# A layer of two long convolutions and a spiking feed-forward block: convolution tiles prepared one group ahead, and half of the first convolution's tiles loaded into all 128 partitions

## The chip, the cores and the metric

The kernel runs on one core of one Trainium2 chip. The metric is device microseconds of one execution; 903.02 us is the median of three runs before the change (899.63 to 913.30).

## The reference

The input u is 16 sequences of 512 tokens with 256 channels, float32. Cut to what matters:

```python
q, k, v = (einsum('blh,dh->bdl', u, W) + b for each)          # three projections
k = causal_conv(k, k_kernel) + k_D * k                          # 512 taps per channel
kv = k * v
y = (causal_conv(kv, ssm_kernel) + D * kv) * q                  # 512 taps per channel
x = layernorm(u + y @ Wo.T + bo)
h = square(relu(x @ W_fc.T)); z = h @ W_proj.T
x = layernorm(x + spikes(z) / 5)     # five steps of a leaky integrate-and-fire unit
```

Each channel has its own 512 taps. A causal convolution of one channel over all sequences is a product with a 512 x 512 lower-triangular Toeplitz matrix.

## The kernel before, in words

Everything is computed in pairs of f16 numbers (high part and the rest), three matmuls for each product. The execution has a start (loads, scales, splits), a first block over channels and a second block over the 16 sequences (from about 440 us), which the diff does not touch.

The first block goes through 256 channels in NG = 32 groups of G = 8; four groups (GPC) make a chunk of 32 channels, for which the projections are computed together, a quarter of the tokens in each step, one chunk ahead. Step g on TensorE (`step`, L749) is: `project` a quarter of the next chunk into PSUM banks 0 to 3 (96 matmuls, L695), `conv1(g)` (96 matmuls in two halves of four channels, L717), `conv2(g-1)` (96 more). Banks 4, 5 and 6, 7 hold the results of conv1 and conv2, double buffered by group. The projection has one set of banks and waits until the quarter before has been read. In the last four groups there is nothing left to project.

A channel's Toeplitz matrix is held as a *window* tile: partition p holds the channel's taps shifted by p, 512 of them for the high and 512 for the low part, so that a slice of 128 columns is a 128 x 128 block. On the DRAM side 16 shifted copies of all taps (`kpad_dram`, written by `spread`, L320, from `ksplit_dram`, eight groups ahead) serve the loads `load_windows` (L334). The loads fill only the first 64 partitions (first convolution, four DMAs of 256 KB for a group of two halves, 4 KB for a partition) or 32 (second convolution, two DMAs of 256 KB). The rest is made on the chip: `mask` (DVE, L999) zeroes the entries above the diagonal, then partitions 64 to 127 are copies of 0 to 63 moved by 64 columns: for the first convolution by ACT (`copy_windows`, L471; in the last four groups half 1 by DVE, L1007), for the second by DVE, in two steps (32 to 64 partitions, L1016, 64 to 128, L1019). Nothing loads the zeros that a shift brings in: they are set once for each buffer.

Buffers: T[0..3] are two groups' windows of the first convolution, reused by g+2 after each half of conv1(g). The second convolution's windows of a group lie in one of three places (`place_of`, L257): T[4..5], T3 (the space of the last two chunks' q, odd groups below 20), T2 (in the space of u16 once all projections are done, even groups from 28). Up to group 20 and from 28 they are loaded and prepared a group ahead of conv2 (`prepared_ahead`, L263). In groups 21 to 27 only T[4..5] is free, so they are loaded after the conv2 before and prepared in the next step.

DVE's step (L1052) is, in order: `times_q(g-2)` (reads conv2's PSUM, L1049), `windows1(g+1)` (two masks), `windows2(g-1)` in groups 21 to 27 alone, `read_projection` (three reads of PSUM, L981 and twice L984: k into ktmp, v, q), `times_v(g)` (reads conv1's PSUM, L1043: kv = k * v), `windows2(g)` where prepared ahead. ACT's step (L473) is: two copies L471 for windows1(g+1), k's high part (`k_part`, L465), kv's high part (L481). GpSimd's step: k's low part (L600), kv's low part (L607). conv1 of a chunk waits for the chunk's k_lo, conv2(g) for kv_lo(g). SP issues all loads in the order of its program, each behind its wait on a semaphore: `spread(s+8)`, `load_windows` of the first convolution for s+2 (each half after its half of conv1(s)), then the second convolution's for s+1 or s.

Of the kernel before, what the change touches and what calls it, by code (L numbers as in the profile page):

```python
# [5 lines left out]
ALU = mybir.AluOpType  # L6
# [7 lines left out]
P = 128  # L14
# [19 lines left out]
NU = 8  # L34
# [40 lines left out]
def build(nc, uT, u, wcat, wk_n, wv_n, bias, bo, k1, k2, kd1, kd2, woT, wfT, wpT, out):  # L75
# [11 lines left out]
    with ExitStack() as ctx:  # L87
# [32 lines left out]
        def part(kb, dt, pattern=None, **dims):  # L120
# [21 lines left out]
        T3 = qy[:, (NC - 2) * CH * COL:].bitcast(F16).rearrange("p (k c a n) -> p k c a n", k=2, c=HG, a=2)  # L142

# [65 lines left out]
        t_in = [sem(f"t_in{n}") for n in range(10)]  # L209
        t3_zero = sem("t3_zero")  # L210
        t_zero, c1_masked, c2_masked, c1_copied, c2_copied = (
            sem(n) for n in ("t_zero", "c1_masked", "c2_masked", "c1_copied", "c2_copied"))
        c1_copied_dve, c1_half, c2_half, c2_widened = (
            sem(n) for n in ("c1_copied_dve", "c1_half", "c2_half", "c2_widened"))
# [40 lines left out]
        IN_T, IN_T2, IN_T3 = range(3)  # L255

        def place_of(g):  # L257

            if g % 2 and g < NG - 3 * GPC:
                return IN_T3  # L260
            return IN_T2 if g % 2 == 0 and g >= NG - GPC else IN_T

        def prepared_ahead(g):  # L263

            return g <= NG - 3 * GPC or g >= NG - GPC

        def users_of(place, g):

            return [n for n in range(g) if place_of(n) == place]
# [4 lines left out]
        def windows2_of(g, half):  # L274
            return (T[:, 4 + half], T2[:, half], T3[:, half])[place_of(g)]

# [6 lines left out]
        def shifted_quarter(windows):  # L283


            t = windows.rearrange("p c a n -> p (c a) n")
            return t[QP:HP, :, QP:L], t[0:QP, :, 0:L - QP]
# [17 lines left out]
        def _(sp):  # L305
# [16 lines left out]
            def load_windows(conv, half, g):  # L322
# [6 lines left out]
                slot = 4 + 2 * place_of(g) + half if conv else g % 2 * 2 + half  # L329
                windows = windows2_of(g, half) if conv else windows1_of(g, half)  # L330
                parts, pieces = (QP, 1) if conv else (HP, PIECES)
                run, c = row // pieces, HG // pieces
                for n in range(pieces):
                    sp.dma_start(windows[0:parts, n * c:(n + 1) * c].rearrange("p c a n -> p (c a n)"),  # L334
                                 bass.AP(first.tensor, first.offset + n * run,
                                         [[ROWS - parts // NCOPY, NCOPY], [-1, parts // NCOPY], [1, run]])
                                 ).then_inc(t_in[slot], 16)
# [22 lines left out]
            def load_windows2(g):  # L360
                earlier = users_of(place_of(g), g)
                for half in range(2):
                    if earlier:
                        sp.wait_ge(c2_half, 2 * earlier[-1] + half + 1)
# [866 lines left out]
```

## Time and profile before

| | us |
|---|---|
| three runs, median (lowest, highest) | 903.02 (899.63, 913.30) |
| the profiled execution, whole | 905.77 |
| its span, first to last instruction | 904.0 |
| busy in it: PE, DVE, ACT, GpSimd | 754.4, 788.2, 514.6, 416.1 |
| mean granted TensorE clock | 0.936 |

The profile is of one execution. Times are from the start of its span; PE is TensorE's matmuls and PEld its weight loads, DVE is VectorE, ACT ScalarE, POOL GpSimd, SPq SyncE's DMA issues. L numbers are lines of the kernel above. [...] A timeline row merges instructions of one form that follow one another; what stands in brackets is the idle time ahead of it and what released it. The DMA share is the mean busy share of 16 engines.

### The profile page before, as it was taken

What the parts mean: (1) busy time and instruction counts of PE and PEld (TensorE: products, weight loads), DVE (VectorE), ACT (ScalarE), POOL (GpSimd) and SP (SyncE); (2) the same over time, 40 slices, a digit from 0 to 9 for tenths busy, and PEclk for the clock granted to TensorE, in tenths of its full rate; (3) what the DMA queues carried; (4) which work ended last, traced back from release to release, by engine and by line L of the source; (5) the groups of instructions that cost most, each with busy time, mean ns of one, the idle gap of its engine ahead of it and who ended that gap; (6) DMA issues with size and microseconds to landing.
All of it is one profiled execution on the core that took longest, in us unless ns stands there. A gap on an engine that the chain in (4) does not pass through costs nothing.

```text
span 904.0 us, 26640 instructions
## 1 busy us (share of the span) xinstructions
PE 754.4 (83%) x11392; PEld 555.6 (61%) x11392; DVE 788.2 (87%) x1155; ACT 514.6 (57%) x560; POOL 416.1 (46%) x307
## 2 busy tenths in 40 slices
PE   0078898888788887867459999999999999999993
PEld 0078898888788877867435555555545555555541
DVE  6898989898889778689766899999999999999885
ACT  2396766666666576423325665655656555666562
POOL 0352333242233122211337866667876666886542
PEclk9999999999999988867669999999999999999997
DMA  9987878788868665678110011111011111011001
GB/s 342 329 216 188 204 172 196 189 196 193 193 163 202 164 166 118 142 153 216 49 41 6 1 48 46 47 46 43 4 46 46 46 46 46 13 33 47 24 23 47
DMA packets 55422, 101.59 MB, mean 112 GB/s; under 512 B 5664, under 2 KB 41376, under 8 KB 53280
## 3 DMA queue, kind: packets, MB, share of 16 engines
q1 hardware_dynamic: 53952, 97.94, 41.7%
q10 hardware_dynamic: 1376, 2.23, 0.7%
q8 instruction: 79, 1.29, 0.6%
q14 instruction: 15, 0.12, 0.1%
HBM read 89.92 MB, written 27.01 MB: 129 GB/s over the span
## 4 chain that ended last, share of the span: by engine, by line
PE 41%; DVE 27%; POOL 15%; issue 10%; DMA 4%; ACT 1%; SPq 1%; POOLq 0%; DVEq 0%; ACTq 0%
PE ps L717 15%; PE ps L695 14%; POOL arena L641 13%; DVE arena L1163 7%; PE ps L811 5%; PE ps L818 4%; DMA arena<-kpad_dram 3%; DVE arena L1016 2%; DVE u_maxima L912 2%; DVE arena L1120 2%; DVE arena L1160 2%; DVE arena L1139 2%; PE ps L792 2%; DVE arena L1145 1%; DVE arena L965 1%
## 5 line engine op out<-in xcount | busy, mean ns | idle before, releaser
L471 ACT ACTIVATE arena<-arena 64x3584 f16<-64x3584 f16 x60 | 188.5, 3181 | 105.8 <-DVE arena L999 105.8
L695 PE MATMUL ps<-arena 128*128 128x96 f16 x3072 | 149.3, 214 | 63.8 <-DVE arena L965 51.1
L717 PE MATMUL ps<-arena 128*128 128x32 f16 (+3 forms) x5184 | 154.3, 184 | 47.3 <-DVE arena L1019 23.6
L641 POOL TENSOR_TENSOR arena<-arena 128x512 f16<-128x512 f32 x128 | 178.9, 1428 | 14.6 <-ACT arena L523 14.2
L695 PEld LDWEIGHTS ps<-arena 128*128 128x128 f16 x3072 | 143.9, 103 | 65.9 <-issue 61.7
L717 PEld LDWEIGHTS ps<-arena 128*128 128x128 f16 x5184 | 149.8, 99 | 50.3 <-issue 48.5
L818 PE MATMUL ps<-arena 128*128 128x512 f16 x768 | 173.2, 379 | 2.8 <-POOL arena L641 2.8
L811 PE MATMUL ps<-arena 128*128 128x512 f16 x768 | 170.8, 379 | 0.9 <-issue 0.9
L600 POOL TENSOR_TENSOR arena<-arena 128x512 f16<-128x512 f32 x32 | 51.3, 1605 | 230.6 <-ACT arena L465 230.6
L1152 DVE TENSOR_TENSOR arena<-arena 128x512 f32<-128x512 f32 x128 | 137.7, 1129 | 10.4 <-POOL arena L641 9.0
L519 ACT ACTIVATE arena<-ps,read_factor 128x512 f32<-128x512 f32 x128 | 87.9, 687 | 78.2 <-PE ps L811 61.3
L818 PEld LDWEIGHTS ps<-arena 128*128 128x128 f16 x768 | 73.9, 98 | 90.6 <-POOL arena L641 9.6
L811 PEld LDWEIGHTS ps<-arena 128*128 128x128 f16 x768 | 74.4, 98 | 86.8 <-issue 1.4
L1163 DVE SCALAR_TENSOR_TENSOR arena<-ps,stair_at,arena 128x512 bf16<-128x512 f32 x128 | 96.1, 751 | 4.5
L523 ACT ACTIVATE arena<-arena 128x512 f16<-128x512 f32 x128 | 79.3, 623 | 29.3 <-DVE arena L1152 28.2
L507 ACT ACTIVATE arena<-arena 128x256 f32<-128x256 f32 x128 | 66.3, 589 | 39.2 <-DVE arena L1131 38.7
L645 POOL TENSOR_TENSOR arena<-arena,eps 128x4 f32<-128x4 f32 x32 | 11.6, 364 | 139.8 <-DVE arena L1125 139.8
L607 POOL TENSOR_TENSOR arena<-arena 128x512 f16<-128x512 f32 x32 | 52.7, 1647 | 36.8 <-ACT arena L481 36.8
L999 DVE TENSOR_TENSOR arena<-arena 64x512 f16<-64x512 f16 (+1 forms) x108 | 51.3, 504 | 18.8 <-DMA arena<-kpad_dram 18.5
L792 PE MATMUL ps<-arena 128*128 128x256 f32 x256 | 60.9, 393 | 1.2 <-ACT arena L500 1.2
L1019 DVE COPY arena<-arena 64x3584 f16<-64x3584 f16 x44 | 58.4, 1365 | 0.7
L792 PEld LDWEIGHTS ps<-arena 128*128 128x128 f32 x256 | 50.7, 199 | 10.2 <-issue 1.6
(104 smaller groups left out, 843.2 us busy)
## 6 DMA issues: line engine op xcount, KB each, us to landing
arena<-kpad_dram SPq DMA_DIRECT2D x172, 256.0 KB, 5.1
kpad_dram<-ksplit_dram SPq DMA_DIRECT2D x64, 256.0 KB, 5.7
qy<-in_uT SPq DMA_DIRECT2D x8, 1024.0 KB, 17.3
arena<-in_u SPq DMA_DIRECT2D x16, 512.0 KB, 4.1
out<-arena SPq DMA_DIRECT2D x16, 512.0 KB, 3.1
qy<-kpad_dram SPq DMA_DIRECT2D x20, 256.0 KB, 6.0
arena<-in_k SPq DMA_DIRECT2D x2, 512.0 KB, 4.9
ksplit_dram<-arena ACTq DMA_DIRECT2D x2, 512.0 KB, 3.8
```

The lines of the kernel that those rows point to most:

```text
L471: nc.scalar.activation(*shifted(windows1_of(s, half)), ACT.Copy).then_inc(c1_copied, 1)
L507: last = nc.scalar.activation(dst[:, j], src[:, j], ACT.Identity, bias=neg_mean[:, half, j:j + 1], scale=inv_root[:, half, j:j + 1])
L519: nc.scalar.activation(relu_h[:, f], PH[:, f % 2], ACT.Relu, scale=read_factor[:, 4:5]).then_inc(relu_ready, 1)
L523: nc.scalar.activation(h16[:, 0, f], h_square[:, f % 4], ACT.Copy).then_inc(h_hi, 1)
L641: nc.gpsimd.tensor_tensor(h16[:, 1, f], h_square[:, f % 4], h16[:, 0, f], ALU.subtract).then_inc(h_lo, 1)
L695: last = nc.tensor.matmul(o, u16[:, x, t, tok:tok + P], wcur[:, r, w, t], start=(k == 0), stop=(k == 3 * DT - 1))
L717: last = nc.tensor.matmul(out[:, ch * COL + delta * B:(ch + 1) * COL], win[:, delta * P:(delta + 1) * P], data(xp, ch)[:, 0:cols], start=( ...
L792: last = nc.tensor.matmul(PW[:, j // 2, (j % 2) * D:(j % 2 + 1) * D], yT[:, t, j * P:(j + 1) * P], wo[:, t], start=(t == 0), stop=(t == DT ...
L811: last = nc.tensor.matmul(PH[:, f % 2], wf16[:, w, t, f * P:(f + 1) * P], x16[:, r, x, t], start=(k == 0), stop=(k == 3 * DT - 1))
L818: return nc.tensor.matmul(PD[:, t], wp16[:, w, f, t * P:(t + 1) * P], h16[:, h, f], start=first, stop=last)
L1152: nc.vector.tensor_tensor(h_square[:, f % 4], relu_h[:, f], relu_h[:, f], ALU.mult).then_inc(square_ready, 1)
L1163: ins = nc.vector.scalar_tensor_tensor(c, y, stair_at[:, n:n + 1], c, ALU.is_gt, ALU.add)
```

## The change

The second convolution's windows get half-slots of their own (`slot_of`): BASE (T[4..5]), QUERY (T3, now to group 19 and its half 1 to group 23), TOKENS (T4, the first quarter of u16, free once the last chunk's first quarter is projected, groups 24 and 26) and LATE (T2, groups 28 and 30). Groups 20 to 23 rotate over three half-slots. All are prepared in step g; half 1 of groups 21 to 23 is loaded in its own step, the others a step ahead. Half 0 of the first convolution is loaded into 128 partitions (512 KB a DMA instead of 256) and masked there, and is copied no more; half 1 stays as it was and is copied by ACT. windows1 is masked two groups ahead (g+2) instead of one. Of the second convolution's 64-partition copies ACT does half 0 and DVE half 1. DVE's step is now times_v(g), read_projection, times_q(g-1), windows2(g), windows1(g+2); ACT's: kv's high part, k's high part, copy of windows2(g) half 0, copy of windows1(g+2) half 1; GpSimd's: kv's low part first. ACT's loop over groups is unrolled. The core of the diff:

```diff
+        T4 = u16[:, :, :, 0:TOK // GPC].rearrange("p k t (c n) -> p k t c n", n=L)
...
+        BASE, LATE, QUERY, TOKENS = range(4)
+        QUERY_UNTIL = NG - 3 * GPC
+        TOKENS_FROM = NG - 2 * GPC
+        def slot_of(g, half):
+            if g >= TOKENS_FROM:
+                return ((LATE if g >= NG - GPC else TOKENS, half) if g % 2 == 0 else (BASE, half))
+            if g < QUERY_UNTIL:
+                return (QUERY, half) if g % 2 else (BASE, half)
+            three = ((BASE, 0), (BASE, 1), (QUERY, 1))
+            return three[(2 * (g - QUERY_UNTIL) + half) % 3]
+        SLOTS = [(place, half) for place in range(4) for half in range(2)]
+        USES = {slot: [(g, h) for g in range(NG) for h in range(2) if slot_of(g, h) == slot] for slot in SLOTS}
+        def use_before(g, half):
+            uses = USES[slot_of(g, half)]
+            n = uses.index((g, half))
+            return uses[n - 1] if n else None
...
+            place, nth = slot_of(g, half)
+            if place == TOKENS:
+                return T4[:, nth].rearrange("p t (c a) n -> p t (c a) n", a=2)
+            t = (T[:, 4 + nth], T2[:, nth], T3[:, nth])[place]
+            return t.rearrange("p (t c) a n -> p t (c a) n", t=2)
...
+        def widened(windows, n):
+            return windows[n:2 * n, :, :, n:L], windows[0:n, :, :, 0:L - n]
...
+                run, c = row // PIECES, HG // PIECES
+                if conv:
+                    place, nth = slot_of(g, half)
+                    for n in range(PIECES if place == TOKENS else 1):
+                        windows, size = windows2_of(g, half)[0:QP], run
+                        if place == TOKENS:
+                            windows = windows[:, n].rearrange("p c n -> p (c n)")
+                        else:
+                            windows, size = windows.rearrange("p t c n -> p (t c n)"), row
+                        sp.dma_start(windows, bass.AP(first.tensor, first.offset + n * run,
+                                                      [[ROWS - QP // NCOPY, NCOPY], [-1, QP // NCOPY], [1, size]])
+                                     ).then_inc(t2_in[2 * place + nth], 16)
+                else:
+                    parts = HP if half else P
+                    for n in range(PIECES):
+                        sp.dma_start(windows1_of(g, half)[0:parts, n * c:(n + 1) * c].rearrange("p c a n -> p (c a n)"),
+                                     bass.AP(first.tensor, first.offset + n * run,
+                                             [[ROWS - parts // NCOPY, NCOPY], [-1, parts // NCOPY], [1, run]])
+                                     ).then_inc(t_in[g % 2 * 2 + half], 16)
...
+            def load_windows2(g, half):
+                if use_before(g, half):
+                    g0, h0 = use_before(g, half)
+                    sp.wait_ge(c2_half, 2 * g0 + h0 + 1)
+                elif slot_of(g, half)[0] == QUERY:
+                    sp.wait_ge(u_lo, NU - len(POOL_PIECES))
+                    sp.wait_ge(u_lo_pool, len(POOL_PIECES))
+                elif slot_of(g, half)[0] == TOKENS:
+                    sp.wait_ge(proj, GPC * (NC - 1) + 1)
+                elif slot_of(g, half)[0] == LATE:
+                    sp.wait_ge(proj, GPC * NC)
+                    sp.wait_ge(c2_half, 2 * (NG - GPC - 2) + 2)
+                load_windows(1, half, g)
+            def loaded_at(g, half):
+                if use_before(g, half):
+                    return max(g - 1, use_before(g, half)[0] + 1)
+                return 0 if slot_of(g, half)[0] == QUERY else TOKENS_FROM if slot_of(g, half)[0] == TOKENS else g - 1
...
+                second = [(g, half) for g in range(1, NG) for half in range(2) if loaded_at(g, half) == s]
+                for g, half in second:
+                    if not use_before(g, half) and slot_of(g, half)[0] != LATE:
+                        load_windows2(g, half)
                 if s + 2 < NG:
                     for half in range(2):
                         sp.wait_ge(c1_half, 2 * s + half + 1)
                         load_windows(0, half, s + 2)
-                if not prepared_ahead(s):
-                    load_windows2(s)
-                if s and s + 1 < NG and prepared_ahead(s + 1):
-                    if s == NG - GPC - 1:
-                        sp.wait_ge(proj, GPC * NC)
-                    load_windows2(s + 1)
...
-            def copy_windows(s, g, half):
-                act.wait_ge(c1_masked, 2 * g + half + 1)
-                nc.scalar.activation(*shifted(windows1_of(s, half)), ACT.Copy).then_inc(c1_copied, 1)
-            def step(s, base, more):
-                if not (isinstance(base, int) and base + s == NG - 1):
-                    copy_windows(s + 1, base + s + 1, 0)
-                    if not (isinstance(base, int) and base + s + 1 >= NG - GPC):
-                        copy_windows(s + 1, base + s + 1, 1)
-                if more:
-                    k_part(s % GPC, (s // GPC + 1) % 2, base + s + GPC)
-                act.wait_ge(kv_ready, base + s + 1)
+            def copy_windows1(s, g):
+                act.wait_ge(c1_masked, 2 * g + 2)
+                nc.scalar.activation(*shifted(windows1_of(s, 1)), ACT.Copy).then_inc(c1_copied, 1)
+            def copy_windows2(g):
+                act.wait_ge(c2_widened, 2 * g + 1)
+                nc.scalar.activation(*widened(windows2_of(g, 0), HP), ACT.Copy).then_inc(c2_copied, 1)
+            def step(s, g, more):
+                act.wait_ge(kv_ready, g + 1)
                 nc.scalar.activation(kv16[:, s % 2, 0], vbuf[:, s // GPC, group_of(s):group_of(s) + GC], ACT.Copy
                                      ).then_inc(kv_hi, 1)
+                if more:
+                    k_part(s % GPC, (s // GPC + 1) % 2, g + GPC)
+                copy_windows2(g)
+                if g + 2 < NG:
+                    copy_windows1(s + 2, g + 2)
             act.wait_ge(ksplit_out, 32)
             act.wait_ge(w_lo, 1)
             for quarter in range(GPC):
                 k_part(quarter, 0, quarter)
-                if quarter < 2:
-                    copy_windows(0, 0, quarter)
-            with act.Fori(0, NC // 2 - 1) as pair:
-                for s in range(PAIR):
-                    step(s, pair * PAIR, True)
-            for s in range(PAIR):
-                step(s, NG - PAIR, s < GPC)
+                if quarter == 1:
+                    copy_windows1(0, 0)
+            copy_windows1(1, 1)
+            for g in range(NG):
+                step(g % PAIR, g, g < NG - GPC)
...
             def step(s, base, more):
-                if more:
-                    k_part(s % GPC, (s // GPC + 1) % 2, base + s + GPC)
                 pool.wait_ge(kv_hi, base + s + 1)
                 nc.gpsimd.tensor_tensor(kv16[:, s % 2, 1], vbuf[:, s // GPC, group_of(s):group_of(s) + GC],
                                         kv16[:, s % 2, 0], ALU.subtract).then_inc(kv_lo, 1)
+                if more:
+                    k_part(s % GPC, (s // GPC + 1) % 2, base + s + GPC)
...
-                    if conv == 0 and isinstance(nth, int) and nth > NG - GPC:
-                        pe.wait_ge(*((c1_copied_dve, nth - (NG - GPC)) if half else (c1_copied, nth + NG - GPC)))
+                    if conv == 0:
+                        pe.wait_ge(*((c1_copied, nth) if half else (c1_masked, 2 * nth - 1)))
                     else:
-                        pe.wait_ge((c1_copied, c2_copied)[conv], 2 * nth + half - 1)
+                        pe.wait_ge((c2_copied_dve if half else c2_copied), nth)
...
+                if conv:
+                    tri, all_taps = windows2_of(g, half)[0:QP, :, :, 0:QP], causal[0:QP, 0:QP]
+                    all_taps = all_taps.unsqueeze(1).unsqueeze(1).to_broadcast([QP, 2, HG, QP])
+                else:
+                    n = HP if half else P
+                    tri = windows1_of(s, half)[0:n].rearrange("p c a n -> p (c a) n")[:, :, 0:n]
+                    all_taps = causal[0:n, 0:n].unsqueeze(1).to_broadcast([n, 2 * HG, n])
+                nc.vector.tensor_tensor(tri, tri, all_taps, ALU.mult).then_inc((c1_masked, c2_masked)[conv], 1)
             def windows1(s, g):
                 for half in range(2):
                     mask(0, s, g, half)
-                if isinstance(g, int) and g >= NG - GPC:
-                    dve.wait_ge(c1_masked, 2 * g + 2)
-                    nc.vector.tensor_copy(*shifted(windows1_of(s, 1))).then_inc(c1_copied_dve, 1)
             def windows2(g):
-                for half in range(2):
-                    mask(1, g, g, half)
-                for half in range(2):
+                if g == 1:
+                    dve.wait_ge(t3_zero, 2)
+                if g == TOKENS_FROM:
+                    nc.vector.memset(T4[HP:P].rearrange("p k t x n -> p (k t) x n")[:, :, :, 0:HP], 0.0).then_inc(t4_zero, 1)
+                    nc.vector.memset(T4[QP:HP].rearrange("p k t x n -> p (k t) x n")[:, :, :, 0:QP], 0.0).then_inc(t4_zero, 1)
+                    dve.wait_ge(t4_zero, 2)
+                def widen(half):
                     dve.wait_ge(c2_masked, 2 * g + half + 1)
-                    nc.vector.tensor_copy(*shifted_quarter(windows2_of(g, half))).then_inc(c2_widened, 1)
-                for half in range(2):
+                    nc.vector.tensor_copy(*widened(windows2_of(g, half), QP)).then_inc(c2_widened, 1)
+                def copy(half):
                     dve.wait_ge(c2_widened, 2 * g + half + 1)
-                    nc.vector.tensor_copy(*shifted(windows2_of(g, half))).then_inc(c2_copied, 1)
+                    nc.vector.tensor_copy(*widened(windows2_of(g, half), HP)).then_inc(c2_copied_dve, 1)
+                if QUERY_UNTIL < g < TOKENS_FROM:
+                    for half in range(2):
+                        mask(1, g, g, half)
+                        widen(half)
+                    copy(1)
...
             def step(s, base, more, chunk, first=False):
                 g = base + s
-                if not (first and s < 2):
-                    times_q((s - 2) % PAIR, g - 2)
-                if not (isinstance(base, int) and g == NG - 1):
-                    windows1((s + 1) % PAIR, g + 1)
-                if g and not prepared_ahead(g - 1):
-                    windows2(g - 1)
+                times_v(s, g, base + (s // GPC + 1) * GPC)
                 if more:
                     if s % GPC == 0 and not (first and s == 0):
                         dve.wait_ge(kv_lo, g)
                     read_projection(s % GPC, (s // GPC + 1) % 2, g + GPC, chunk + s // GPC + 1)
-                times_v(s, g, base + (s // GPC + 1) * GPC)
-                if prepared_ahead(g):
-                    if g == 1:
-                        dve.wait_ge(t3_zero, 2)
-                    windows2(g)
+                if g:
+                    times_q((s - 1) % PAIR, g - 1)
+                windows2(g)
+                if g + 2 < NG:
+                    windows1((s + 2) % PAIR, g + 2)
```

## Rows read from the trace of the kernel before

**Rows 1.** The page: busy time and share of each engine; TensorE's granted clock in 40 slices
```profile
PE 754.4 (83%) x11392; PEld 555.6 (61%) x11392; DVE 788.2 (87%) x1155; ACT 514.6 (57%) x560; POOL 416.1 (46%) x307
...
PEclk9999999999999988867669999999999999999997
```

**Rows 2.** Busy times by stage, columns in the first line
```profile
core 0: us, PE busy (x) PEld busy (x) DVE busy (x) ACT busy (x) POOL busy (x), PEclk, DMA share, GB/s
76.07:303.47 227.40, 197.25 (x5735) 194.14 (x5733) 204.59 (x260) 151.76 (x83) 68.84 (x40) 0.93 0.81 191
303.47:402.80 99.33, 76.58 (x2170) 75.09 (x2166) 78.83 (x106) 53.86 (x30) 19.68 (x16) 0.84 0.65 148
402.80:430.20 27.40, 21.32 (x654) 20.87 (x650) 26.95 (x31) 8.27 (x5) 5.73 (x3) 0.76 0.74 192
```

**Rows 3.** Waits: engine, line, releaser; us in total, times, longest
```profile
ACT arena L471 <- DVE arena L999: 105.8, 31, 7.2
...
PE ps L717 <- DVE arena L1019: 23.6, 6, 6.8
```

**Rows 4.** Timeline of one group: start, us, engine, line, operation, count [idle before]
```profile
275.23 0.74 DVE L981 SCALAR_TENSOR_TENSOR arena<-ps,read_factor,arena 128x512 f32<-128x512 f32 x1
...
275.89 0.67 DVE L984 TENSOR_TENSOR arena<-ps,arena 128x512 f32<-128x512 f32 x1
276.49 0.67 DVE L984 TENSOR_TENSOR qy<-ps,arena 128x512 f32<-128x512 f32 x1
277.09 0.73 DVE L1043 SCALAR_TENSOR_TENSOR arena<-ps,read_factor,arena 128x512 f32<-128x512 f32 x1
277.74 0.47 DVE L999 TENSOR_TENSOR arena<-arena 32x256 f16<-32x256 f16 x2
278.25 2.22 DVE L1016 COPY arena<-arena 32x3840 f16<-32x3840 f16 x2
...
280.50 2.09 DVE L1019 COPY arena<-arena 64x3584 f16<-64x3584 f16 x2
...
281.30 0.63 ACT L465 ACTIVATE arena<-arena 128x512 f16<-128x512 f32 x1
...
282.01 1.71 POOL L600 TENSOR_TENSOR arena<-arena 128x512 f16<-128x512 f32 x1 [9.09 <-ACT arena L465]
282.62 0.75 DVE L1049 SCALAR_TENSOR_TENSOR qy<-ps,read_factor,qy 128x512 f32<-128x512 f32 x1
283.29 2.02 DVE L999 TENSOR_TENSOR arena<-arena 64x512 f16<-64x512 f16 x2
283.68 1.34 POOL L607 TENSOR_TENSOR arena<-arena 128x512 f16<-128x512 f32 x1
284.03 6.27 ACT L471 ACTIVATE arena<-arena 64x3584 f16<-64x3584 f16 x2 [1.58 <-DVE arena L999]
```

**Rows 5.** Timeline of PE in groups 1 and 2
```profile
88.14 4.24 PE L695 MATMUL ps<-arena 128*128 128x96 f16 x96
92.21 2.65 PE L717 MATMUL ps<-arena 128*128 128x64 f16 x96
```

**Rows 6.** Timeline: a pair of DVE copies beside GpSimd
```profile
269.85 4.01 DVE L1019 COPY qy<-qy 64x3584 f16<-64x3584 f16 x2
...
270.91 2.00 POOL L607 TENSOR_TENSOR arena<-arena 128x512 f16<-128x512 f32 x1
```

**Rows 7.** DMA queues, 18 to 36 us: totals
```profile
DMA packets 2192, 7.22 MB, mean 401 GB/s; under 512 B 145, under 2 KB 261, under 8 KB 2192
```

**Rows 8.** Busy times of two microseconds, columns as in rows 2
```profile
366.00:368.00 2.00, 2.00 (x52) 2.00 (x50) 0.75 (x2) 0.83 (x1) 0.00 (x0) 1.00 1.12 229
```

**Rows 9.** The page: DMA issues, count, KB of one, us to landing (median)
```profile
arena<-kpad_dram SPq DMA_DIRECT2D x172, 256.0 KB, 5.1
```

**Rows 10.** The chain that ended last, 310 to 330 us: start, us, what
```profile
312.85 6.68 DMA arena<-kpad_dram
```

**Rows 11.** Timeline of PE from 430 to 442 us
```profile
435.81 3.66 PE L717 MATMUL ps<-arena 128*128 128x64 f16 x96 [6.83 <-DVE arena L1019]
```

More of the change, by code:

```diff
@@ L328, in load_windows @@
                     sp.wait_ge(kpad_out[g % NKP], 32 * (g // NKP + 1))
[L329 to L337, printed above, removed]
+                run, c = row // PIECES, HG // PIECES
[17 more added lines that the diff above has]
+                                     ).then_inc(t_in[g % 2 * 2 + half], 16)
             def load_w(chunk, r):
@@ L381, in _ @@
                         load_windows(0, half, s + 2)
-                if not prepared_ahead(s):
-                    load_windows2(s)
-                if s and s + 1 < NG and prepared_ahead(s + 1):
-                    if s == NG - GPC - 1:
-                        sp.wait_ge(proj, GPC * NC)
-                    load_windows2(s + 1)
+                for g, half in second:
+                    if use_before(g, half) or slot_of(g, half)[0] == LATE:
+                        load_windows2(g, half)
                 if s == NG - 3:
@@ L1004, in windows1 @@
                     mask(0, s, g, half)
-                if isinstance(g, int) and g >= NG - GPC:
-                    dve.wait_ge(c1_masked, 2 * g + 2)
-                    nc.vector.tensor_copy(*shifted(windows1_of(s, 1))).then_inc(c1_copied_dve, 1)
             def windows2(g):
-                for half in range(2):
-                    mask(1, g, g, half)
-                for half in range(2):
+                if g == 1:
[5 more added lines that the diff above has]
+                def widen(half):
                     dve.wait_ge(c2_masked, 2 * g + half + 1)
-                    nc.vector.tensor_copy(*shifted_quarter(windows2_of(g, half))).then_inc(c2_widened, 1)
-                for half in range(2):
+                    nc.vector.tensor_copy(*widened(windows2_of(g, half), QP)).then_inc(c2_widened, 1)
+                def copy(half):
                     dve.wait_ge(c2_widened, 2 * g + half + 1)
-                    nc.vector.tensor_copy(*shifted(windows2_of(g, half))).then_inc(c2_copied, 1)
+                    nc.vector.tensor_copy(*widened(windows2_of(g, half), HP)).then_inc(c2_copied_dve, 1)
[4 more added lines that the diff above has]
+                    copy(1)
+                else:
+                    for half in range(2):
+                        mask(1, g, g, half)
+                    for half in range(2):
+                        widen(half)
+                    copy(1)
             dve.wait_ge(id_done, 2)
@@ L1033, in _ @@
             read_projection(GPC - 1, 0, GPC - 1, 0, PAS[(GPC - 1) % 2])
+            windows1(1, 1)
             dve.wait_ge(u_lo, NU - len(POOL_PIECES))
```

52 lines of the change are left out of this document (14 added, 38 removed).

## The prediction, made before the changed kernel was run

> **What bounds the kernel now.** I began with the busy shares and the slices of the page [rows 1]: no engine is full over the span, and the behaviour falls into two parts. From 440 us on (the second block: output projection, norms, feed-forward) the diff touches nothing; all that follows is about the first part, the 32 channel groups. Then the same stretches by stage [rows 2], cut where the first convolution's PSUM is read (L1043) for groups 0, 20 and 28 and last for group 31. Groups 0 to 19 take 227.40 us, 11.37 each, with DVE 90% busy, PE 87% and DMA 0.81; groups 20 to 27 take 99.33 us, 12.42 each, with nothing full; the last three intervals 27.40 us, 9.13 each, DVE 98% busy. Then the waits [rows 3]: ACT stands 105.8 us before its shifted copies (L471) for DVE's masks, and PE 23.6 us for DVE's copies of the second convolution's tiles. Last, the timeline of one group [rows 4], whose DVE row is nearly gapless from 277.09 to 285.2.
>
> Without interference a group costs DVE: times_v 0.65 (start to start, 277.09 to 277.74), two small masks 0.50, two 32-partition widenings 2.25, two 64-partition copies 2.12, times_q 0.67, two 64-partition masks 0.74, the projection's three reads 0.66 + 0.60 + 0.60 = 1.86: 8.8 us in all. PE needs 4.1 for the projection of one quarter and 2 x 2.5 for the two convolutions, 9.1 us [rows 5]. Measured is 11.37, for two reasons. First, two GpSimd operations fall on DVE's f16 copies: one pair of copies took 4.01 beside L607 (itself 2.00 instead of 1.34) against 2.09 without [rows 4, 6], and a pair of masks 2.02 instead of 0.74. That is 1.2 to 1.9 us a group. Second, windows1(g+1) is masked in group g, then ACT copies its two halves one after the other (6.27 us, [rows 4]), and only then can conv1(g+1) finish, so PE waits and DVE waits for PE. In groups 21 to 27 the second convolution's windows are loaded only when the buffer comes free, in the group itself: 6.68 us of DMA stand alone in the chain [rows 10].
>
> **Part by part.** Let t be the end of conv1(g) on PE.
>
> *Copies.* The first convolution's half 0 arrives complete in 128 partitions: one of ACT's two L471 copies goes (3.19 us). ACT takes in its place one of DVE's two L1019 copies, so ACT keeps two copies of 3.1 to 3.2 plus kv_hi and k_hi, 7.6 us a group, and DVE drops 1.06: 8.8 to 7.75 us. The mask of 128 partitions instead of 64 has the same 512 elements in a partition; I take the same 0.37 us (bounds 0.37 and twice that).
>
> *Order on DVE.* times_v(g) from t+0.15, three projection reads to t+2.7; times_q(g-1), whose conv2 ended at t+2.5, to t+3.4; masks to 3.9, widening 0 to 5.0, widening 1 to 6.1, copy to 7.2, masks of windows1(g+2) to 7.9. ACT: copy of windows2 half 0 from 5.1 to 8.3, copy of windows1(g+2) half 1 to 11.4. That last one is not needed until conv1(g+2), more than a group later: the 6.27 us chain is off the path. kv_hi(g+1) is queued on ACT behind it and starts some 2 us after times_v(g+1) instead of at once; conv2(g+1) comes a whole group later, so nothing waits, but GpSimd's two operations land at about 2.6 to 5.2 of their group. The PSUM reads cover only the part to 3.4; the second operation meets masks and widening. I charge DVE 1.2 of interference (bounds 0 and 1.9): 7.75 + 1.2 = 9.0 us.
>
> *PE.* conv2(g-1) ends at t+2.5, the projection may overwrite its banks when the reads are over, t+2.75; project to 6.9, conv1(g+1) to 9.4. So PE sets 9.4 us a group at full clock. conv2(g) needs ACT's copy, 8.3 to 9.4: just in time. With waits of about 0.3 us the granted clock should stay at its upper level; before, it fell to the lower one (half) after longer waits: 0.93 in the mean of groups 0 to 19 and 0.84 in the next eight [rows 2], and one convolution took 3.66 behind a wait of 6.83 against 2.65 [rows 5, 11].
>
> *DMA.* The 64-partition loads of windows run with the engines fully busy at 229 GB/s, and over groups 0 to 19 191 GB/s at a share of 0.81 make 236 when full [rows 2, 8]; the stretch near the start that is mostly input loads, in pieces of the same 4 KB but into 128 partitions, runs at 401 GB/s [rows 7]. Half 0 of conv1 doubles from 0.52 to 1.05 MB a group. At 401 GB/s it takes 2.6 us, today's 0.52 MB at 236 take 2.2: +0.4. At the old rate for all the bytes it would be 4.4, +2.2. I take +0.4 (bounds 0, the two rates' full difference, and +2.2), since the row with 128 partitions is the nearer in shape: DMA goes from 0.81 x 11.37 = 9.2 to 9.6 us a group, just above PE's cycle, and each load of windows1 is issued 7 us before its mask. The number of issues on SP stays 8 a group.
> [...]
>
> All three resources now sit at 9.0 to 9.6 us in a loop with small waits. I take 9.8 a group (bounds 9.4, PE alone, and 10.7, what today's DVE work of 8.8 comes to with 1.9 of interference).
>
> *Groups 20 to 27.* Groups 21, 22 and 23 share three half-slots, so their half 1 is loaded in their own group, at t+1.3 behind the windows1 loads; landing is 5.1 us after issue [rows 9], t+6.4, where DVE wants it at 5.0. Mask, widening, copy and masks1 then end at 9.6, at the limit: 10.4 us each. The other five are loaded a group ahead (two into the finished quarter of u16, after two memsets of 0.5 + 0.3): 9.8. Sum 5 x 9.8 + 3 x 10.4 = 80.2 against 99.33.
>
> *Groups 28 to 31.* Without projections PE needs only 5.0, and a new ring decides: times_q(g-1) 0.7, masks 0.5, widening 1.1, ACT's copy 3.2 (it was 1.06 on DVE), conv2(g) 2.5, and 0.5 for handing over: 8.5. PE idles 3.5 us in it, and conv2 after such a wait takes 3.66 [rows 11], so up to 9.7. From L1043 of group 28 to the last L1049 were 37.75 us (402.80 to 440.55: conv2 ends at 439.47 [rows 11], and 1.1 for the last read); now 2.5 + 4 x 8.5 to 9.7 + 0.75 = 37.3 to 42.0. I take +3.
>
> *Start.* windows1(1) is masked before L1043 in both kernels; 0. ACT's unrolled loop: 0 too, it has 1.8 us of idle time in each group (9.4 - 7.6).
>
> *Sum* against the profiled execution, 905.8 us (span 904.0): 20 x (11.37 - 9.8) = -31.4; 99.3 - 80.2 = -19.1; tail +3.0; together -47.5, 858.3. As a share, 0.948. The profiled execution is 2.8 above the median of 903.02, so I predict 0.948 x 903 = 856 us.
>
> **The rivals.**
> *The interference stays and grows.* ACT's late kv_hi puts both GpSimd operations on the widenings; these slip, ACT's copy slips, conv2 starts late, PE idles and its clock falls. For it: the pair at 4.01 [rows 6]. Against it: DVE has 1.6 us to spare (9.4 - 7.8). Then 10.7 a group: 28 x 0.9 = 25 more, 881. [...]
> *The 128-partition loads bring no rate.* Then 9.2 + 2.2 = 11.4 us of DMA a group to group 23; 24 to 27, without spreads, 9.8. For it: the source rows are the overlapping, unaligned rows of kpad_dram in both, only the destination differs. Gain: 0 + 4 x 1.0 + 4 x 2.6 - 3 = 11: about 892.
> *Slower.* The same price, and the loads cannot queue seamlessly, since each starts only when conv1 or conv2 frees its buffer: the 2.2 us a group in which DMA rests today (11.37 - 9.2) remain. This decides once half 1 of windows1(g+2) lands later than its mask at t+7.2. Then 13.6 a group for 24 groups, 20 x 2.2 + 4 x 1.2 = 49 more, less 7 from the rest: some 945. Against it: the slack between landing (t+5.5) and mask is 1.7 us, and the loads are a group ahead.
> *Better.* No interference and a quiet tail: 9.4 a group and no tail cost, 28 x 0.4 + 3 = 14 less, 842.
>
> **How the numbers follow.** Forecast 0.60 (own range 847 to 873), stays-and-grows 0.17, no rate 0.09, slower 0.05, better 0.09. The range 842 to 884 leaves out the no-rate and slower cases. A measurement tells about 2% from no change, that is 885 and 921: faster 0.85, same 0.10, slower 0.05.
>
> **What would show it.** Right: L1043 some 9.8 us apart in groups 0 to 19, granted clock near 1.0 there, DMA share above 0.9 at 260 GB/s or more, ACT's copy of windows1 without wait for masks, no DMA wait over 2 us before masks in groups 24 to 27. Wrong: DMA at 1.0 and about 236 GB/s with DVE waiting for it (no rate); pairs of widenings at 3 to 4 us and L1043 10.7 apart (interference). Wrong too if the last four groups come out far from 9 us each.

## The result, and the profile after

The changed kernel takes 971.34 us (median of four runs, 963.66 to 974.87) against 907.4 (median of four) for the one before on the same chip: 1.072 times, 95% interval 1.066 to 1.077. It is slower; 856 was forecast. The profiled execution has a span of 966.5. The page (busy time, and the granted clock in 40 slices) answers to [rows 1]:

```profile
PE 774.6 (80%) x11392; PEld 574.4 (59%) x11392; DVE 733.8 (76%) x1121; ACT 531.9 (55%) x564; POOL 395.1 (41%) x307
...
PEclk9998798897888888977776999999999999999997
```

PE's work is the same 11392 matmuls, DVE has 54 us less to do, and nobody is busier in share. By stage, cut at the read of conv1 (now L1095) of groups 0, 20, 28 and 31 as in [rows 2] (span, busy PE, PEld, DVE, ACT, POOL, granted clock, DMA share, GB/s):

```profile
78.60:351.85 273.25, 210.79 (x5671) 207.01 (x5672) 167.38 (x240) 152.61 (x81) 47.88 (x40) 0.85 0.85 195
351.85:458.05 106.20, 81.68 (x2263) 79.89 (x2259) 69.53 (x100) 58.54 (x32) 20.04 (x16) 0.86 0.82 179
458.05:491.20 33.15, 18.00 (x557) 17.45 (x555) 20.75 (x26) 20.01 (x9) 3.48 (x3) 0.76 0.90 208
```

Groups 0 to 19 come 13.66 us apart instead of 11.37: 45.9 us of the loss. Groups 20 to 27 cost 6.9 more, the last three intervals 5.8, the time ahead of group 0 another 2.5. Of the 45.9, 28.2 are idle time of PE that the profile puts down to "issue" (next lines), 13.5 are the same matmuls taking longer at a lower clock, and 4.1 are PE's waits for DVE's reads of PSUM. The DMA engines, at a share of 0.85 in a stage 20% longer, are busy 11.6 us a group instead of 9.2, and the rate when full is 195 / 0.85 = 229 GB/s, where it was 236: the 128-partition loads brought bytes and no rate. The clock fell from 0.93 to 0.85.

Where PE waits in groups 0 to 19 (releaser; us in total, times, longest):

```profile
PE ps L749 <- issue: 34.2, 15, 4.0
PE ps L728 <- issue: 24.0, 12, 3.8
PE ps L728 <- DVE qy L1018: 4.1, 8, 2.7
```

The same for the kernel before:

```profile
PE ps L717 <- issue: 20.4, 16, 2.4
PE ps L695 <- issue: 9.6, 10, 2.1
```

and DVE in the changed kernel:

```profile
DVE arena L1095 <- PE ps L749: 66.1, 20, 7.6
DVE arena L1038 <- DMA arena<-kpad_dram: 20.6, 14, 2.6
DVE qy L1101 <- PE ps L749: 19.1, 11, 3.4
```

DVE waits 85 us for PE and 21 for tiles. PE waits 58 us for nothing that the profile shows, in pieces up to 4 us. The chain of waits over this stage, by line, for the kernel before and then the changed one:

```profile
by line: PE ps L717 46.9%; PE ps L695 39.9%; issue 13.3%
```

```profile
by line: PE ps L728 35.8%; PE ps L749 34.0%; issue 23.6%; DVE arena L1015 2.4%; DVE qy L1018 2.0%; DVE arena L1018 2.0%; DVE arena L1095 0.2%
```

These lines say what the prediction did not read: in the kernel before the whole chain of groups 0 to 19 was PE's, 13.3% of it such issue time (30 us). DVE was 90% busy, waited 20 us for PE (10.9 of them before L1043), and did not set the end.

The timeline of PE in the changed kernel shows where it stands still:

```profile
137.39 4.82 PE L728 MATMUL ps<-arena 128*128 128x96 f16 x72 [3.17 <-issue]
142.05 5.23 PE L749 MATMUL ps<-arena 128*128 128x64 f16 x192
147.41 4.25 PE L728 MATMUL ps<-arena 128*128 128x96 f16 x96
151.50 0.75 PE L749 MATMUL ps<-arena 128*128 128x64 f16 x23
156.25 2.83 PE L749 MATMUL ps<-arena 128*128 128x16 f16 x73 [4.00 <-issue]
158.94 3.53 PE L749 MATMUL ps<-arena,qy 128*128 128x64 f16 x96
162.32 3.81 PE L728 MATMUL ps<-arena 128*128 128x96 f16 x86
169.30 0.96 PE L728 MATMUL ps<-arena 128*128 128x96 f16 x10 [3.16 <-issue]
170.06 5.80 PE L749 MATMUL ps<-arena 128*128 128x64 f16 x192
176.15 2.41 PE L728 MATMUL ps<-arena 128*128 128x96 f16 x53 [0.28 <-DVE qy L1018]
180.85 2.00 PE L728 MATMUL ps<-arena 128*128 128x96 f16 x43 [2.29 <-issue]
182.69 2.34 PE L749 MATMUL ps<-arena 128*128 128x64 f16 x84
188.26 0.46 PE L749 MATMUL ps<-arena 128*128 128x64 f16 x12 [3.23 <-issue]
```

The rows at 137.39, 169.30 and 180.85 begin in the middle of the projection's 96 matmuls, those at 156.25 and 188.26 in the middle of a half of conv1; no wait of the program stands there. Count the matmuls from one standstill to the next: 72 + 192 + 96 + 23 = 383, then 73 + 96 + 86 = 255, 10 + 192 + 53 = 255, 43 + 84 = 127. They are 3, 2, 2 and 1 times 127.5, to half a matmul. The groups have 288, so this is no property of a group. It holds for every standstill of 0.5 us or more in groups 0 to 19, in the kernel before and in each run below that has any: from one to the next it is 127 or 128 matmuls, or a multiple (254 to 256, 382 or 383, 510 or 511, and so on). The queue that carries instructions, in the same stage, with the window loads' landing times below it (KB of one, us from issue):

```profile
q8 instruction: 45, 0.74, 1.3%
...
arena<-kpad_dram SPq DMA_DIRECT2D x41, 512.0 KB, 6.6
arena<-kpad_dram SPq DMA_DIRECT2D x61, 256.0 KB, 7.8
```

45 packets for 11343 matmuls and weight loads (the stage's PE and PEld counts): one for 252, that is for 126 matmuls. So PE seems to stand still where its next block of instructions has not arrived, and behind a standstill the granted clock is at times lower: the 72 matmuls behind 3.17 us of waiting took 4.82 us, 67 ns each at a mean granted clock of 0.65, against 44 in the row of 96 at 147.41, at 1.00; it is 0.50 from 156.25 to 159.10, behind 4.00 us, and 1.00 from 180.85 to 182.85, behind 2.29. That it is the instructions is inferred from count and queue, and no trace shows it directly; that traffic makes it longer is tested below.

### The profile page after: what moved, and what is told of

It is laid out like the page before. It is cut to its first block, busy times and chain, and to the rows that moved or that the text cites. A ratio compares the mean times of both kernels' runs of the same rounds, so it can differ in the third digit from the quotient of the medians.

```text
span 966.5 us, 26537 instructions
## 1 busy us (share of the span) xinstructions
PE 774.6 (80%) x11392; PEld 574.4 (59%) x11392; DVE 733.8 (76%) x1121; ACT 531.9 (55%) x564; POOL 395.1 (41%) x307
## 4 chain that ended last, share of the span: by engine, by line
PE 41%; DVE 21%; issue 16%; POOL 15%; DMA 3%; ACT 2%; SPq 1%; POOLq 0%; DVEq 0%; ACTq 0%
PE ps L749 15%; PE ps L728 14%; POOL arena L674 12%; DVE arena L1209 7%; PE ps L844 5%; PE ps L851 4%; DVE arena L1166 2%; DVE arena L1206 2%; PE ps L825 2%; DVE arena L1185 2%; DVE arena L1191 1%; DVE arena L1015 1%; DMA arena<-kpad_dram 1%; POOL arena L681 1%; ACT arena L507 1%
## 5 line engine op out<-in xcount | busy, mean ns | idle before, releaser
L728 PE MATMUL ps<-arena 128*128 128x96 f16 x3072 | 158.7, 219 | 88.6 <-DVE arena L998 51.1
L749 PE MATMUL ps<-arena 128*128 128x64 f16 (+2 forms) x5088 | 161.0, 188 | 70.2 <-issue 58.1
L728 PEld LDWEIGHTS ps<-arena 128*128 128x128 f16 x3072 | 152.4, 106 | 92.2 <-issue 82.2
L749 PEld LDWEIGHTS ps<-arena 128*128 128x128 f16 x5088 | 156.6, 102 | 73.3 <-issue 71.5
L674 POOL TENSOR_TENSOR arena<-arena 128x512 f16<-128x512 f32 x128 | 178.8, 1429 | 14.6 <-ACT arena L556 14.1
L638 POOL TENSOR_TENSOR arena<-arena 128x512 f16<-128x512 f32 x32 | 38.1, 1189 | 346.5 <-ACT arena L511 346.5
L502 ACT ACTIVATE arena<-arena 64x3584 f16<-64x3584 f16 x32 | 102.1, 3190 | 49.7 <-DVE arena L1038 49.2
L851 PEld LDWEIGHTS ps<-arena 128*128 128x128 f16 x768 | 73.9, 98 | 90.5 <-POOL arena L674 9.6
L844 PEld LDWEIGHTS ps<-arena 128*128 128x128 f16 x768 | 74.4, 98 | 86.9 <-issue 1.4
L507 ACT ACTIVATE arena<-arena 64x3584 f16<-64x3584 f16 x21 | 67.0, 3190 | 66.4 <-DVE arena L1054 66.4
L1038 DVE TENSOR_TENSOR arena<-arena 128x1024 f16<-128x1024 f16 (+2 forms) x106 | 57.5, 565 | 40.6 <-DMA arena<-kpad_dram 39.7
L1095 DVE SCALAR_TENSOR_TENSOR arena<-ps,read_factor,arena 128x512 f32<-128x512 f32 x32 | 24.0, 749 | 78.1 <-PE ps L749 78.0
L507 ACT ACTIVATE qy<-qy 64x3584 f16<-64x3584 f16 x11 | 35.1, 3191 | 42.2 <-DVE qy L1054 42.2
```

Of the source, the lines that this page charges most:

```text
L502: nc.scalar.activation(*shifted(windows1_of(s, 1)), ACT.Copy).then_inc(c1_copied, 1)
L507: nc.scalar.activation(*widened(windows2_of(g, 0), HP), ACT.Copy).then_inc(c2_copied, 1)
L674: nc.gpsimd.tensor_tensor(h16[:, 1, f], h_square[:, f % 4], h16[:, 0, f], ALU.subtract).then_inc(h_lo, 1)
L728: last = nc.tensor.matmul(o, u16[:, x, t, tok:tok + P], wcur[:, r, w, t], start=(k == 0), stop=(k == 3 * DT - 1))
L749: last = nc.tensor.matmul(out[:, ch * COL + delta * B:(ch + 1) * COL], win[:, delta * P:(delta + 1) * P], data(xp, ch)[:, 0:cols], start=( ...
L844: last = nc.tensor.matmul(PH[:, f % 2], wf16[:, w, t, f * P:(f + 1) * P], x16[:, r, x, t], start=(k == 0), stop=(k == 3 * DT - 1))
```

## The experiments

Theory 1: the changed kernel is slow since its additional DMA traffic makes PE's instructions late. Theory 2: tiles land late where they are needed. Theory 3: the new order of DVE, ACT and GpSimd is slow. Names beginning with a_ are built on the changed kernel, b_ on the one before.

**Without the first convolution's loads.** The loads of groups 2 to 31 are left out; the tiles of groups 0 and 1 serve all others, and DVE's masks wait for no later load (the results are wrong by it).

```diff
                         sp.wait_ge(c1_half, 2 * s + half + 1)
-                        load_windows(0, half, s + 2)
+                        if half == 0:
+                            sp.wait_ge(kpad_out[(s + 2) % NKP], ...)
```

> The changed kernel with the loads of the first convolution's windows left out from group 2 on (the tiles of groups 0 and 1 are used again; masks, copies, all other transfers and all instructions of PE stay). 1.5 MB of 2.6 MB a group are gone. Theory 1 (PE's sequencer stalls, put down to issue in the middle of a run of matmuls without a wait, are instructions that arrive late behind the window traffic): the stalls nearly vanish, groups 0 to 19 come 9.4 to 10 us apart instead of 13.7, whole time 850 to 870. Theory 2 (the windows land late and DVE's masks wait): the same spacing, but PE's issue stalls stay at 2 to 4 us where they were. Theory 3 (the new order of DVE, ACT and GpSimd is itself a slow ring): spacing stays above 12 us, whole time above 930.

> The kernel before with the same loads left out (1 MB of 2.1 MB a group). Theory 1: PE was the bound before too, with 1.3 to 2.5 us of issue stalls a group; they go, and spacing falls from 11.4 to 10.0 to 10.7, where DVE's 8.8 us and the interference with GpSimd bound it; whole time 860 to 880. If DVE had been the bound before, as the prediction had it: spacing stays at 11 or more in groups 0 to 19 and the time falls only by the loads that groups 21 to 27 wait for.

One run each: 873.3 and 866.2. The stages of a_no1, and the first of b_no1:

```profile
76.21:281.69 205.48, 186.42 (x5671) 183.96 (x5672) 195.00 (x239) 148.63 (x81) 67.94 (x40) 0.98 0.37 106
281.69:366.31 84.62, 72.31 (x2214) 71.47 (x2211) 80.30 (x101) 61.31 (x33) 23.78 (x16) 0.95 0.26 72
366.31:395.87 29.56, 18.75 (x611) 18.55 (x609) 20.88 (x27) 19.22 (x9) 3.49 (x3) 0.85 0.47 140
```

```profile
76.40:278.76 202.36, 187.20 (x5742) 185.22 (x5739) 198.22 (x259) 150.56 (x82) 66.90 (x40) 0.97 0.38 109
```

PE's waits in a_no1 in that stage:

```profile
PE ps L729 <- DVE qy L1019: 11.1, 16, 2.7
PE ps L750 <- POOL arena L634: 4.7, 5, 1.1
PE ps L750 <- ACT arena L508: 2.9, 4, 0.7
```

No issue time is left before PE's matmuls, with the same instructions and positions; in b_no1 1.1 us remain of 30. Spacing falls to 10.27 and 10.12, the clock rises to 0.98 and 0.97. Theory 1 holds as far as "traffic": PE's standstills come with it, before as after. Theory 3 falls. Theory 2 is not excluded by this pair, since late tiles are gone here too, but in the changed kernel's groups 0 to 19 PE waits 58.2 us for "issue" and only 4.1 for another engine, so tiles that land late at DVE (20.6 us) hardly reach PE. Where the forecast had 9.8, the ring of engines gives 10.27, and without this traffic the changed order is no faster than the old one. DVE is then 95% busy (a_no1) and 98% (b_no1): it is the next bound.

**One part undone, one part alone.** a_64 loads half 0 into 64 partitions again; ACT copies both halves, DVE makes both copies of the second convolution. b_128 is the kernel before with half 0 in 128 partitions and without its copy.

```diff
-                    parts = HP if half else P
+                    parts = HP
```

```diff
-                parts, pieces = (QP, 1) if conv else (HP, PIECES)
+                parts, pieces = (QP, 1) if conv else (HP if half else P, PIECES)
```

Both diffs are cut to the loading; the copies, the mask's size and the waits follow it.

> The changed kernel with one part undone: half 0 of the first convolution is loaded into 64 partitions again and ACT copies both halves; DVE makes both copies of the second convolution. Slots a group ahead and the order of the PSUM reads stay. Theory 1 and 2: traffic back at 2.1 MB a group; faster than the kernel before, 0.95 to 0.99 of it. Theory 3: slower than before, ratio 1.03 or more.

> The kernel before with this part alone: half 0 of the first convolution in 128 partitions, its copy on ACT gone, all else as before. Theory 1 and 2: slower than before by most of what the change loses, ratio 1.03 to 1.07, with PE's issue stalls longer (theory 1) or DVE's masks waiting for DMA (theory 2). Theory 3: no slower, 0.98 to 1.01, since a 3.2 us copy is gone.

a_64: 915.92, ratio to before 1.008 (1.004 to 1.012). b_128: 971.20, ratio 1.068 (1.064 to 1.072). The one loading edit makes the whole loss; slots and order alone gain nothing (a_64 has the old work of DVE and ACT, so it does not test the relief of these engines). PE's waits of b_128 in groups 0 to 19, and those of a_64:

```profile
PE ps L693 <- issue: 34.9, 15, 4.2
PE ps L716 <- issue: 34.3, 15, 4.0
```

```profile
PE ps L744 <- issue: 13.0, 14, 1.9
PE ps L744 <- POOL arena L628: 12.3, 5, 3.2
PE ps L723 <- DVE qy L1013: 10.2, 13, 2.7
PE ps L723 <- issue: 8.6, 6, 2.0
```

b_128 has 69 us of issue time in place of 30. a_64 has 22, 8 fewer than before (b_pad, below, has 37 at the time of the kernel before, so a few microseconds between two traces say little), and 22 of new waits: for GpSimd's low part of k (L628), whose high part stands behind ACT's copies, and for the projection's PSUM reads (L1013). The expectation of 0.95 to 0.99 missed.

**More bytes that nobody waits for.** 512 KB a group from DRAM to DRAM.

```diff
                         load_windows(0, half, s + 2)
+                        if half == 0:
+                            sp.dma_start(extra_dram[s], k1...).then_inc(extra_out, 16)
```

> The kernel before with one more transfer a group: 512 KB from DRAM to DRAM in rows of 4 KB, put between the window loads where the changed kernel reads its additional 512 KB; no engine waits for it. It adds bytes and nothing else. If traffic delays PE's instructions (theory 1): PE's issue stalls grow from 1.5 us a group to about 3, spacing in groups 0 to 19 goes from 11.4 to 13 or more, whole time 940 to 980. If the changed kernel lost only by tiles that land late in the place where they are needed (theory 2): the loads queue behind it too, but issue stalls stay at 1.5 us a group; 910 to 930.

924.7: spacing 11.95, issue time 41.8 us in groups 0 to 19, DMA waits of DVE 12.2. The sign is theory 1's: 11.8 us more issue time in a stage 11.5 us longer. The size is not: issue time is 2.1 us a group where 3 were expected, and the whole time lies where theory 2 had it (910 to 930). It is one run, and b_pad shows 6.7 us more issue time without a longer execution, so this run supports theory 1 only weakly. With these bytes groups 0 to 19 run at a better rate (227 GB/s at a share of 0.87, 261 when full, against 236).

**Why the 128-partition loads have no rate.** Five kernels vary the source of half 0's loads or the layout, with destination and bytes as in the changed kernel; b_pad is the kernel before with the padding. All but the padded ones load wrong taps.

```diff
 # a_plain: one contiguous block
-    [[ROWS - parts // NCOPY, NCOPY], [-1, parts // NCOPY], [1, run]]
+    [[run, P], [1, run]]                      # on ksplit_dram[n, 0:]
 # a_odd: the same on ksplit_dram[0, 1:]
 # a_split: kpad_dram[0, 0, P:]
+    [[ROWS, NCOPY], [run, P // NCOPY], [1, run]]
 # a_near: ksplit_dram[n, 0:]
+    [[run * P // NCOPY - 64, NCOPY], [run, P // NCOPY], [1, run]]
 # a_pad, b_pad: ROWS 2048 larger
```

> The changed kernel with its 128-partition loads reading one contiguous 512 KB block of DRAM (the high and low taps as they were split) instead of 128 overlapping rows that lie in 16 copies 524,544 bytes apart: same bytes, same 4 KB rows, same destination, other source (so the first convolution's half 0 has wrong taps). If the source pattern holds the rate at 229 to 236 GB/s: these loads run at 350 GB/s or more, the DMA share of groups 0 to 19 falls from 0.85 to 0.75, spacing from 13.7 to 12 or less, time about 920. If the destination or the total of bytes sets it: no change, 960 to 975.

> As a_plain (909.7 us; the 128-partition loads read one contiguous block), but from an address two bytes later, so that all rows are unaligned as those of the shifted copies are (half 0 has wrong taps here too). If alignment is what slows the changed kernel's loads: back to 955 to 975, landing 6.5 us. If not: 905 to 915, landing 4.6 us.

> As a_plain, but aligned rows, eight in a row from each of the 16 copies, none overlapping: the access pattern is again 16 copies by 8 rows, and each copy's 8 rows go to 8 neighbouring partitions (wrong taps in half 0). [...]

> As a_split (964.1 us), but the 16 runs of 8 rows lie one behind the other in one block of 512 KB (each 128 bytes closer than contiguous, so that the pattern stays 16 x 8) instead of in 16 copies 524,544 bytes apart; aligned, wrong taps in half 0. If the dealing of 16 x 8 rows to the engines and partitions is the cause: 955 to 970 as a_split. If the distance of the 16 copies in DRAM is the cause: 905 to 920 as a_plain.

> The changed kernel with the 16 shifted copies 4 KB further apart in DRAM (pitch 528,640 bytes instead of 524,544), nothing else. If the near power of two of the pitch makes the engines meet in the same part of DRAM: window loads faster, DMA share of groups 0 to 19 below 0.78, time 915 to 945. If not: 0.99 to 1.01 of the changed kernel, 965 to 975.

> The kernel before with the same padding of 4 KB. If the pitch matters: 0.96 to 0.98 of the kernel before, with PE's issue stalls below 1 us a group. If not: 0.99 to 1.01.

| kernel | us | spacing, groups 0 to 19 | landing, 512 and 256 KB loads | issue time there | DMA share, GB/s |
|---|---|---|---|---|---|
| changed | 971.3 | 13.66 | 6.6, 7.8 | 58.2 | 0.85, 195 |
| a_plain | 909.7 | 11.59 | 4.6, 6.6 | 34.8 | 0.87, 230 |
| a_odd | 929.3 | 12.55 | 4.7, 6.6 | 43.5 | 0.82, 212 |
| a_split | 964.1 | 13.28 | 6.5, 7.5 | 55.0 | 0.86, 200 |
| a_near | 964.5 | 13.60 | 6.3, 7.5 | 57.4 | 0.85, 196 |
| a_pad | 964.7 | 13.54 | 6.5, 8.0 | 58.5 | 0.86, 197 |
| before | 907.4 | 11.37 | none, 5.1 | 30.0 | 0.81, 191 |
| b_pad | 906.0 | 11.53 | none, 4.8 | 36.7 | 0.80, 188 |

a_plain, a_odd, a_split and a_near are one run each; the others are medians. The two that decide, by their DMA issues and totals in groups 0 to 19, a_plain first:

```profile
arena<-ksplit_dram SPq DMA_DIRECT2D x41, 512.0 KB, 4.6
DMA packets 22470, 53.32 MB, mean 230 GB/s; under 512 B 2608, under 2 KB 13488, under 8 KB 21204
```

```profile
arena<-ksplit_dram SPq DMA_DIRECT2D x40, 512.0 KB, 6.3
DMA packets 22477, 53.35 MB, mean 196 GB/s; under 512 B 2612, under 2 KB 13492, under 8 KB 21209
```

a_near and a_plain read the same bytes of the same block but for 128 bytes here and there, into the same partitions, in as many packets. The form differs, 16 runs of 8 rows against 128 rows, and 55 us of 62 hang on it. Most of a_near's rows do not start at multiples of 4 KB as a_plain's do; nor do those of a_odd, and they land in 4.7 us. a_split's rows do not overlap and start at multiples of 256 bytes from the array's start, and they land in 6.5 us as the changed kernel's in 6.6: neither overlap nor unaligned starts explain the 6.6. The distance of the 16 copies (a_near against a_split) and their near power of two (a_pad; b_pad 905.99, ratio 0.998, 0.994 to 1.001) matter little or nothing. a_odd is 20 us slower than a_plain, which was neither of its two expected outcomes; besides its alignment it reads the first block for both pieces, where a_plain reads two, so that alignment is the reason is a guess and not shown. That the form is what costs is shown; why it costs is not.

**One split array, no shifted copies.**

```diff
-    first = kpad_dram[conv, 0, P + (2 * g + half) * row:]
+    first = ksplit_dram[conv, max((2 * g + half) * row - P, 0):]
-    [[ROWS - parts // NCOPY, NCOPY], [-1, parts // NCOPY], [1, run]]
+    [[1, parts], [1, run]]                    # and no spread
```

> The changed kernel with all windows (both convolutions) read as overlapping rows of the one split array, each row one element further, and the 16 copies never written: no spreads, which are a quarter of a group's bytes and 64 transfers (the shift goes the wrong way, so all taps are wrong; it shows what such a layout would cost). If 128-row patterns from one place run as fast as in a_odd: spacing in groups 0 to 19 about 10.3 as without the first convolution's loads, PE's issue stalls under 0.5 us a group, 865 to 885. If overlapping rows in one place are slow: 930 or more.

936.8: spacing 12.70, share 0.65, 168 GB/s, landing 5.2 and 7.1, issue time 47.9. The lower range is missed, 930 or more came: a fifth of the bytes gone (42.65 MB in groups 0 to 19 against 53.19), and PE's standstills stay. Half 0's 512 KB land in 5.2 us here, in a_odd in 4.7, so rows that overlap in one place may cost something of their own; all window loads changed their form here, and the cause stays open. It also says that the DMA share does not measure the standstills: with 0.65 they are 48 us, with 0.81 (before) 30. Over all runs they go rather with the time that the 256 KB window loads take to land: 0 to 1 us where that is 3.8 to 4.0, 22 to 42 at 4.8 to 5.2, 35 and 44 at 6.6 (a_plain, a_odd), 48 at 7.1 (a_mirror), 55 to 69 from 7.5 up.

No version beat the kernel before with the whole computation; b_pad can't be told from it.

## Why the prediction was wrong, by its steps

- **What bounds groups 0 to 19** ("measured is 11.37, for two reasons"): wrong, and the main error. It counted DVE's work and PE's waits for copies, and took PE's 9.1 us at full clock. In the trace PE is busy 9.86 us a group (197.25 in 20, at a clock of 0.93) and stands another 1.5 for "issue": together the 11.37. The forecast relieved DVE and ACT, which did not set the end. With that relief, the new slots and order, and the same bytes in the form that lands fast, the changed kernel takes 909.7 (a_plain, one run), no less than before. Slots and order without the relief gave 1.008 (a_64).
- **The DMA term** ("I take +0.4, bounds 0 and +2.2"): mis-sized. It measured +2.4, just above the upper bound. The comparison with the input loads, same 4 KB and 128 partitions, had another access pattern. The prediction went by the 4 KB and the 128 partitions alone and took their 401 GB/s; with the window loads groups 0 to 19 ran at 229 GB/s when full, against 236. No run shows the bound of 0: even in the form that lands fast (a_plain) the same bytes take 0.87 x 11.59 = 10.1 us of DMA a group, +0.9. As a_plain is level with the kernel before and with a_64, it is the form of the loads, and hardly the number of bytes, that was missed.
- **What a slower load does**: the "slower" rival named 13.6 us a group; 13.66 came. That closeness is in part luck: its reason, half 1 landing after its mask, was a lesser part (DVE waits 20.6 us for DMA, PE stands 58.2). Its 945 fell short in the rest: it had groups 20 to 31 at 3 us less than before, they took 12.6 more, and the start took 2.5 more.
- **The ring without DMA** (9.8): 10.27 in a_no1, 0.5 low. DVE is busy 9.75 there, not 9.0.
- **The mask of 128 partitions** ("the same 512 elements in a partition"): wrong. It is 1024 elements, since the block that it covers is as wide as it has partitions, and it takes 0.69 us instead of 0.37, near the upper bound. DVE's work is so 8.1 us a group and not 7.75.
- **Interference** (1.2, bounds 0 and 1.9): in the changed kernel DVE's busy time is 8.4 us a group, and its widenings and copies run undisturbed, but only while DVE waits 85 us for PE. In a_no1, where it does not, GpSimd's operations fall on the widenings, as the first rival had it (the pair of 4.30 us below runs beside L639, 1.16 us from 172.51, and L634, 2.19 us from 173.62; the undisturbed pair takes 2.22): DVE is busy 9.75, about 1.7 over its work of 8.1. So the new order did not remove the interference. A pair of widenings and the wide mask in the changed kernel's timeline, then a pair of widenings in a_no1's:

```profile
206.58 2.22 DVE L1054 COPY qy<-qy 32x3840 f16<-32x3840 f16 x2
221.23 0.69 DVE L1038 TENSOR_TENSOR arena<-arena 128x1024 f16<-128x1024 f16 x1
```

```profile
172.53 4.30 DVE L1055 COPY qy<-qy 32x3840 f16<-32x3840 f16 x2
```

- **Groups 20 to 27**: 80.2 forecast, 106.2 measured. Without the first convolution's loads they take 84.6 with the new slots (a_no1) and 84.8 without (b_no1), and with all loads 97.65 (a_64) against 99.33 before: the slots bought no more than 1.7 us in any pair.
- **The tail**: the three intervals of groups 28 to 31 are 29.56 in a_no1 against 27.40, 9.85 each: 0.15 above the 8.5 to 9.7 of the ring, and slower as forecast. With the loads 33.15.
- **The clock** ("should stay at its upper level"): 0.85 in the mean of groups 0 to 19, and 0.50 in single windows (156.25 to 159.10). The lower level, one half, is in the trace of before as well (0.50 from 435.81 to 439.47). Where there are no standstills it is 0.98 (a_no1).

## What to carry to other kernels

Read the chain of waits of the stage before any engine's busy share, and take issue time in the middle of a run of matmuls as a term of its own: count the matmuls between standstills. Set the chain beside the list of waits, for it can mislead: in a_64 it runs through GpSimd's lines with 78.1% "issue", where PE's own issue time is 22 us of 238. In this long unrolled program the queue of instructions took 1.3% of the 16 DMA engines' time in the changed kernel's groups 0 to 19, and bytes that nobody waits for were not free: 924.7 against 907.5 in one run. The same 512 KB landed in 4.6 us as 128 rows of one block and in 6.3 as 16 x 8 rows (a_plain, a_near): compare a load only with one whose access pattern has the same form.

## What was not expected of the hardware

- In groups 0 to 19 of every run that has them PE's standstills of 0.5 us and more, up to 4.6 us long, lie 127 or 128 matmuls apart (with their weight loads) or a multiple of it; where window loads are few (a_no1 and b_no1, DMA share 0.37 and 0.38) none is longer than 0.5 us, with 0 to 1 us of issue time in all.
- 512 KB as 16 x 8 rows into 128 partitions landed 6.3 to 6.6 us after issue; as 128 rows from the same block as those that took 6.3, in 4.6.
- With half 0's loads in 128 partitions in the 16 x 8 form groups 0 to 19 ran at no better rate than with 64 partitions: 229 GB/s when full against 236.
